# Attention and mixture-of-experts layer: the experts' slots split into a part for three batches and a part for the last

**Profile.** How to read it: one execution, slowest core, us unless ns; L and a number is a source line. 1 busy time by engine, 2 the same in 40 slices (tenths; PEclk the granted TensorE clock), 3 DMA queues, 4 the chain that set the end, 5 groups by cost and what they waited for, 6 DMA issues and landing times. The chain is left out here.

```text
span 694.3 us, 13605 instructions
## 1 busy us (share of the span) xinstructions
PE 573.8 (83%) x5257; PEld 298.6 (43%) x5257; DVE 505.4 (73%) x1032; ACT 369.4 (53%) x535; POOL 236.9 (34%) x282
## 2 busy tenths in 40 slices
PE   3999889998998999999999989986312899999750
PEld 2555423333334333343334333322212888888740
DVE  4666687898998999889889989602687555665527
ACT  4555206566564766556565657584240555666530
POOL 4100001314221312121232123431475568888730
PEclk9999857999999999999999999998555899999985
DMA  6899600201210320113112102010430122222239
GB/s 144 277 306 363 221 0 1 92 32 65 89 61 32 122 63 8 55 61 123 32 61 92 62 31 93 31 30 1 154 119 24 54 77 83 81 78 76 80 106 298
DMA packets 50594, 65.59 MB, mean 94 GB/s; under 512 B 7600, under 2 KB 41520, under 8 KB 50544
## 3 DMA queue, kind: packets, MB, share of 16 engines
q1 hardware_dynamic: 46800, 54.68, 23.8%
q0 software_dynamic: 3744, 10.23, 4.8%
HBM read 41.43 MB, written 21.89 MB: 91 GB/s over the span
## 5 line engine op out<-in xcount | busy, mean ns | idle before, releaser
L608 ACT ACTIVATE arena<-bank 128x1024 f32<-128x1024 f32 (+3 forms) x256 | 211.8, 864 | 161.7 <-PE bank L1044 160.6
L725 DVE TENSOR_REDUCE negmax<-bank 128x1 f32<-128x512 f32 x256 | 159.8, 682 | 7.1 <-PE bank L920 6.6
L1041 PE MATMUL bank<-q_st,k_st 64*128 64x512 f16 (+3 forms) x512 | 117.1, 345 | 2.3 <-ACT arena L608 1.7
L998 PE MATMUL bank<-arena,v_all 128*32 128x512 f32 (+3 forms) x1024 | 116.8, 528 | 1.3 <-POOL arena L517 0.8
L1044 PE MATMUL bank<-maxrow,pick 64*128 64x512 f16 (+3 forms) x512 | 115.3, 340 | 0.0
L920 PE MATMUL bank<-k_st,q_st 64*128 64x512 f16 x256 | 92.2, 398 | 9.1 <-DVE negmax L725 6.3
L516 POOL TENSOR_TENSOR pool_tick<-half_neg 128x1 f32<-128x1 f32 x64 | 12.4, 193 | 232.2 <-ACT arena L608 231.6
L915 PE MATMUL bank<-k_st,q_st 64*128 64x128 f16 (+2 forms) x448 | 59.2, 252 | 3.3 <-DVE wr_lo L710 1.3
L1466 DVE TENSOR_TENSOR h_lo<-h,h_hi 128x512 f16<-128x512 f32 x39 | 27.1, 694 | 47.8 <-ACT h_hi L1289 47.8
L1570 PE MATMUL bank<-xt,w_slot 128*128 128x128 f16 x936 | 61.3, 224 | 0.0
L920 PEld LDWEIGHTS bank<-k_st,q_st 64*128 64x128 f16 x256 | 23.1, 94 | 87.2 <-DVE negmax L725 59.6
(11 more groups left out here) (209 smaller groups left out, 911.7 us busy)
## 6 DMA issues: line engine op xcount, KB each, us to landing
k_dram<-arena SPq DMA_DIRECT2D x32, 256.0 KB, 3.4
q_st<-q_dram SPq DMA_DIRECT2D x16, 512.0 KB, 4.1
k_st<-k_dram SPq DMA_DIRECT2D x16, 512.0 KB, 4.9
q_dram<-arena SPq DMA_DIRECT2D x16, 256.0 KB, 3.3
w_early<-in_L_ffn_w_dram SPq DMA_DIRECT2D x8, 512.0 KB, 3.6
w_in<-in_L_ffn_w_dram SPq DMA_DIRECT2D x8, 512.0 KB, 4.7
arena<-ys_dram SPq DMA_DIRECT2D x8, 512.0 KB, 7.5
arena<-in_x_dram SPq DMA_DIRECT2D x4, 512.0 KB, 4.7
```

What stands on the lines that cost most here:

```text
L608: act.activation(probs[:, u % 4, 2 * pair:2 * pair + 2, 0:n], bank[:, 2 * pair:2 * pair + 2, 0:n], ACT.Exp).then_inc(s_exp, 1)
L725: ins = dve.tensor_reduce(negmax[:, par, q, c:c + 1], bk_, X, ALU.max, negate=True)
L998: last = pe.matmul(bank[32 * j:32 * j + 32, SUM_BANK, q0:T], v_all[:, b if g >= 0 else b - 1, half, kt, h:h + 32], probs[:, kt, j, 0:T - q ...
L1041: pe.matmul(bank[:, j, 0:T - q0], k_st[rows_of(j), g, half, piece, kt * P:(kt + 1) * P], q_st[rows_of(j), g, half, piece, q0:T], start=Tru ...
```

**Timings so far.**

| | before |
|---|---|
| median of 3 runs | 695.54 us |
| profiled execution | 696.0 us |
| its span | 694.3 us |
| PE busy | 573.8 us (83%) |
| DVE busy | 505.4 us (73%) |
| ACT busy | 369.4 us (53%) |
| POOL busy | 236.9 us (34%) |
| row_hot<-count_h,my_row x4 (routing) | 6.8 us |
| DMA_INDIRECT xs and ys_dram, x39 each | 51.5 and 51.1 us |
| w_slot<-arena x39 | 48.4 us |

**Reference program.**

```python
def _L0_xattn_ref(x, cross_input, ...):          # H = 16, D = 16
    q, k, v = heads(x @ Wq + bq), heads(x @ Wk + bk), heads(x @ Wv + bv)
    y = softmax(where(causal, q k^T / 4, -inf)) @ v
    qc, kc, vc = heads(x @ Wcq + bcq), heads(cross_input @ Wck + bck), heads(cross_input @ Wcv + bcv)
    y = y + softmax(qc kc^T / 4) @ vc
    return y.reshape(B, T, C) @ Wp + bp

def _L0_ffn_ref(x, router_w, w1, w2):            # 8 experts, 256 -> 512 -> 256, top 2
    tokens = x.reshape(-1, hidden)
    topk_vals, topk_idx = jax.lax.top_k(tokens @ router_w.T, 2)
    weights = jax.nn.softmax(topk_vals, axis=-1)
    h = gelu(einsum('td,edf->etf', tokens, w1)); out_all = einsum('etf,efd->etd', h, w2)
    return sum(weights * out_all of the two chosen experts)

x = x + tanh(g_xattn[0]) * _L0_xattn_ref(_layernorm(x), ctx_512, ...)
x = x + tanh(g_ffn[0]) * _L0_ffn_ref(_layernorm(x), ...)
```

**Patch.** The tokens are split into two parts: the 12 tiles of batches 0 to 2 and the 4 tiles of batch 3, with a routing, slots, gather and scatter buffers of their own. Since each part rounds up its slots by itself, there are 31 + 15 = 46 slots in place of 39. Part 0 is routed inside the last two steps of the last batch's attention: VectorE's routing at (step, unit) (2, 4), (2, 7), (3, 2), (3, 6), and two more tiles of TensorE, "rank" and "inverse". The last batch's finish and part 1's routing are put between the slots of part 0 and written after fixed slot numbers on each engine. The read-back, weighted sum and store of batches 0 to 2 come in slots 34 to 45; that of batch 3 after the last slot, in two halves. Expert weights are converted in all four batches, one of 16 matrices per step, where before eight were converted in batches 0 and 3 and eight after the attention. The residual of batches 0 to 2 goes to DRAM instead of staying in SBUF, the slots' buffers lie where q, k and v lay, and the slot loop is fully unrolled on every engine. The arithmetic of a slot is unchanged.

```diff
-    x2_dram = nc.dram_tensor("x2_dram", [B * TT * P, 2 * C], F16).ap()
+    N_OF = ((B - 1) * TT, TT)
+    SLOTS_OF = tuple((2 * n * P + NE * (P - 1)) // P for n in N_OF)
+    SLOTS = sum(SLOTS_OF)
+    x2_dram = [nc.dram_tensor(f"x2_dram{p}", [n * P, 2 * C], F16).ap() for p, n in enumerate(N_OF)]
+    ys_dram = [nc.dram_tensor(f"ys_dram{p}", [2 * n * P + m * P, C], F32).ap()
+               for p, (n, m) in enumerate(zip(N_OF, SLOTS_OF))]
+    x1_dram = nc.dram_tensor("x1_dram", [(B - 1) * T, C], F32).ap()
+    x1_rows = x1_dram.rearrange("(b t p) c -> b p t c", t=TT, p=P)
+    def part_of(s):
+        return (0, s) if s < SLOTS_OF[0] else (1, s - SLOTS_OF[0])
...
+                if last:
+                    tiles += {(2, 7): [("rank", 0, 0)], (3, 6): [("inverse", 0, 0)]}.get((g, u), [])
...
+            probs_mem = sb("probs_mem", [P, 8192], F32)
+            probs = probs_mem[:].rearrange("p (a b c) -> p a b c", a=4, b=4)
+            w_hi = carve(probs_mem, 0, [P, CP, C], F16)
+            w_lo = carve(probs_mem, 1280, [P, CP, C], F16)
+            bias_hl = carve(probs_mem, 2560, [P, 2, KT, P], F16)
+            back = carve(probs_mem, 0, [P, 2, 2, TT, C], F32)
+            x1_in = carve(probs_mem, 4096, [P, 2, TT, C], F32)
+            back_late = carve(probs_mem, 6144, [P, 2, TT, C], F32)
...
+            w_slot = carve(qk, 0, [P, RB, 2, 2, W_COLS], F16)
+            v_flat = v_all[:].rearrange("p b w t n -> p (b w t n)")
+            V_WORDS = 2 * TT * VROW
+            h32 = carve(v_flat, 0, [P, 2, FT, P], F32)
...
-                        if first or last:
-                            c = g + (G if last else 0)
-                            wait(sp, s_elo, c)
-                            sp.dma_start(w_early[:].rearrange("p (k n) -> p k n", k=(KT, FT)[c % 2]),
-                                         expert_rows(c)).then_inc(s_wload, 16)
+                        c = b * G + g
+                        wait(sp, s_elo, c)
+                        sp.dma_start(w_early[:].rearrange("p (k n) -> p k n", k=(KT, FT)[c % 2]),
+                                     expert_rows(c)).then_inc(s_wload, 16)
...
-                    sp.dma_start(x1_all[:, bass.ds(b, 1)].rearrange("p a t c -> p (a t) c"), xa[:]).then_inc(s_x1out, 16)
+                    sp.dma_start(x1_rows[b], xa[:]).then_inc(s_x1out, 16)
                 batch(0, True, False)
                 for b in range(1, B - 1):
                     batch(b, False, False)
                 batch(B - 1, False, True)
+                sp.wait_ge(s_rowlo, B + 1)
+                for half, rows in enumerate((rows_hi, rows_lo)):
+                    sp.dma_start(x2_dram[1][:, half * C:(half + 1) * C].rearrange("(t p) n -> p t n", p=P),
+                                 rows).then_inc(s_rowout, 16)
+                def outputs_back(b):
+                    for choice in range(2):
+                        at = choice * N_OF[0] * P + b * T
+                        sp.dma_start(back[:, b % 2, choice], ys_dram[0][at:at + T].rearrange("(t p) c -> p t c", p=P)
+                                     ).then_inc(s_back[b], 16)
+                    sp.dma_start(x1_in[:, b % 2], x1_rows[b]).then_inc(s_back[b], 16)
+                def result(b):
+                    sp.wait_ge(s_acc, 4 * (b + 1))
+                    sp.dma_start(out_rows[b].rearrange("t p c -> p t c"), x1_in[:, b % 2]).then_inc(s_out, 16)
+                for n in range(RB):
+                    sp.wait_ge(s_yout[n], 16 * ((SLOTS_OF[0] + RB - 1 - n) // RB))
                 sp.wait_ge(s_x1out, 16 * (B - 1))
+                outputs_back(0)
+                outputs_back(1)
+                result(0)
+                sp.wait_ge(s_out, 16)
+                outputs_back(2)
+                result(1)
+                result(2)
+                for n in range(RB):
+                    sp.wait_ge(s_yout[n], 16 * ((SLOTS + RB - 1 - n) // RB))
+                for h in range(2):
+                    for choice in range(2):
+                        at = choice * N_OF[1] * P + h * 2 * P
+                        sp.dma_start(back_late[:, choice, 2 * h:2 * h + 2],
+                                     ys_dram[1][at:at + 2 * P].rearrange("(t p) c -> p t c", p=P)).then_inc(s_late[h], 16)
+                for h in range(2):
+                    sp.wait_ge(s_accl, h + 1)
+                    sp.dma_start(out_rows[B - 1, 2 * h:2 * h + 2].rearrange("t p c -> p t c"),
+                                 xa[:, 2 * h:2 * h + 2]).then_inc(s_out, 16)
+                sp.wait_ge(s_out, 16 * (B + 1))
...
+                        if last and g == G - 1:
+                            slots_of_tokens(0)
+                        c = b * G + g
+                        pool.wait_ge(s_ehi, c + 1)
+                        pool.tensor_tensor(we[:, c // 2, c % 2, 1, :], w_early[:], we[:, c // 2, c % 2, 0, :],
+                                           ALU.subtract).then_inc(s_elo, 1)
...
+                def gather(s):
+                    p, at = part_of(s)
+                    if at == 0:
+                        pool.wait_ge(s_rowout, 32 * (B - 1 + p) + 1)
+                        pool.wait_ge(s_inverse[p], 1)
+                    wait(pool, s_st, s - RB + 1)
+                    pool.indirect_dma_start(xs[:, s % RB, :], None, x2_dram[p][:, :],
+                                            bass.IndirectOffsetOnAxis(ap=source[p][:, at:at + 1], axis=0)
+                                            ).then_inc(s_xs[s % RB], 16)
+                def scatter(s):
+                    p, at = part_of(s)
+                    if at == 0:
+                        pool.wait_ge(s_inverse[p], 2)
+                    pool.wait_ge(s_yev, s + 1)
+                    pool.indirect_dma_start(ys_dram[p][:, :], bass.IndirectOffsetOnAxis(ap=target[p][:, at:at + 1], axis=0),
+                                            y_sb[:, s % RB, :], None).then_inc(s_yout[s % RB], 16)
+                for s in range(RB):
+                    gather(s)
+                pool.wait_ge(s_crossed, 1)
+                yg = y[:, :, (G - 1) * 64:G * 64]
+                pool.tensor_tensor(yg, yg, part[:].rearrange("p t j d -> p t (j d)"), ALU.add).then_inc(s_yadd, 1)
+                for s in range(SLOTS):
+                    if s + RB < SLOTS:
+                        gather(s + RB)
+                    scatter(s)
+                    if s == 8:
+                        pool.wait_ge(s_var2, B)
+                        pool.tensor_tensor(rstd[:], var_eps[:], half_neg[:], ALU.pow).then_inc(s_rstd2, 1)
+                    if s == 14:
+                        pool.wait_ge(s_rowhi, B)
+                        pool.tensor_tensor(rows_lo, xn2[:], rows_hi, ALU.subtract).then_inc(s_rowlo, 1)
+                    if s == 25:
+                        slots_of_tokens(1)
...
+                            if last and g == G - 1 and u == 7:
+                                act.wait_ge(s_gap[0], 1)
+                                act.activation(gap_e[0][:], gap[0][:], ACT.Exp).then_inc(s_gexp[0], 1)
+                            if u == 5:
+                                c = b * G + g
...
+                for s in range(SLOTS):
+                    if s + 2 < SLOTS:
+                        turned_rows(s + 2)
+                    if s + 1 < SLOTS:
+                        gelu(s + 1)
+                    output(s)
+                    if s == 2:
+                        act.wait_ge(s_rowout, 32 * (B - 1) + 1)
+                        for a in range(KT):
+                            act.wait_ge(s_step, step_done(f"y{a}"))
+                            act.activation(yt_hi[:, a, :], step_bank(f"y{a}"), ACT.Copy).then_inc(s_ythi, 1)
+                    if s == 13:
+                        for a in range(KT):
+                            act.wait_ge(s_step, step_done(f"x{a}"))
+                            act.activation(x2t[:, 0, a, :], step_bank(f"x{a}"), ACT.Copy).then_inc(s_x2hi, 1)
+                    if s == 14:
+                        act.wait_ge(s_xn2, B)
+                        act.activation(rows_hi, xn2[:], ACT.Copy).then_inc(s_rowhi, 1)
+                act.wait_ge(s_gap[1], 1)
+                act.activation(gap_e[1][:], gap[1][:], ACT.Exp).then_inc(s_gexp[1], 1)
...
+                            if last and g == 2 and u == 4:
+                                best_two(0, 0)
+                                best_two(0, 1)
+                                choose(0)
+                            if last and g == 2 and u == 7:
+                                dve.wait_ge(s_free, ring_index(b, n - 1)[0] + 1)
+                                place_ranks(0)
+                                place_tiles(0)
+                                place_slots(0)
+                                mark(0, 0)
+                            if last and g == 3 and u == 2:
+                                mark(0, 1)
+                                experts_of_slots(0)
+                            if last and g == 3 and u == 6:
```

(203 more changed lines are left out.)

813 lines of the change are left out of this document (316 added, 497 removed).

**Outcome.** New time over old: 0.9628, so faster.

The changed kernel takes 670.12 us (median of 4 runs, 668.75 to 672.93) against 696.57 us (median of 4 runs, 694.41 to 701.61) for the kernel before: ratio 0.9628, 95% interval 0.959 to 0.9667, 26 us faster. The forecast was 667 us, range 653 to 683.

A forecast was written before the change was run, and what follows sets the result against it. The prediction took TensorE to bound attention, then a hole, then GpSimd to set the slots; 52 + 12.5 us gained against 22.7 + 13 us paid gave 665 us of span, 667 us measured, range 653 to 683.

The forecast's parts named there:

- The hole: Between the last product with V (477.6 us) and the first scatter (544.42 us): nearly goes, 52 us gained.
- attention was to end at 486 us: Attention's end: 8 us later, for rank and inverse tiles, eight weight conversions moved into batches, and setup.
- the first scatter was to follow 6.5 us later: Start of the slots: first scatter about 6.5 us after attention ends, at 492.5 us.
- the rows were taken to be gathered before attention ends: Start of the slots: part 0's rows can be gathered before attention ends; no separate size given.
- A row misread: Slots before the change: 38 intervals between scatters from 544.42 to 667.57 us, 123.2 us, 3.24 us each.
- the old tail: After the scatter at 667.57 us in the kernel before: 694.3 - 667.57 = 26.7 us.
- What bounds a slot: Slots: GpSimd almost without slack, 32.34 of 40 us busy; TensorE about 3.0 us a slot, VectorE about 2.0 us.
- Seven more slots: Slots added by the change: 7 x 3.24 = 22.7 us paid, making 45 intervals of 145.8 us.
- Work between the slots: Among the slots: GpSimd's routing work, TensorE's finish and routing, waits at fixed places, read-backs crowding gathers; together 13 us.
- strongest way to end slower: Slots: engines wait in turn, VectorE stretches GpSimd's descriptor writing; 4.0 us mean gives 687 us; slower overall 0.02.
- The tail: After the last scatter: 8 sums in two halves on a quarter of the data, about 14 us, 12.5 us gained.
- The total: Whole kernel: last scatter at 651 us plus 14 us tail, 665 us of span, 667 us measured.

**Why the prediction was right, and which of its steps were off.**

**The main cause.** The change makes the kernel 26 us faster because nearly all of the 66.8 us between the last product of attention and the first scatter of the slots is gone: 11.4 us are left. Behind the last scatter another 11.9 us went; paid for it were 37.7 us more between the scatters, seven slots' worth among them, and 3.7 us in attention. Three parts of the change that shorten the stretch were each measured by a run. Routing three batches' tokens inside the last attention: with this routing put back behind the attention, the stretch was 22.8 us longer and the kernel 17 us slower. The last batch's finish between the slots: with it in one piece ahead of them, the stretch was 19.5 us longer and the kernel 14.6 us slower. The eight weight conversions moved into attention: with them left out of the kernel before, the stretch was 11.5 us shorter. The sum, 53.8 us, lies 1.6 us short of the 55.4 us that went. The parts were taken singly, two from the changed kernel and one from the kernel before, so where they overlap is not shown. Nor is the clock separated from them: TensorE, mostly idle in the old stretch (busy 17.72 of the 57 us from 487 to 544 us), had a granted clock of 0.55 there, and its part of the chain ran at that clock.

**The hole.** The forecast had the first scatter at 492.5 us; it is at 492.69. That agreement is luck, for two terms missed and cancelled: attention was to end at 486 us and ended at 481.3, and the first scatter was to follow 6.5 us later and followed 11.4 us later.

Attention paid 3.7 us for the change, not 8. SyncE's loads of q show where. The fifth is issued at 131.23 us before and 132.12 us after the change, the last at 392.58 and 393.44 us: 0.9 us lies ahead of the fifth, where executions of the same instructions differ by more (130.73 us in the run with the routing put back), and nothing is lost from there to the last, so the weight conversions moved into the middle batches cost nothing that shows, though VectorE was 89% busy there. From the last load to the last product with V it is 85.1 us before, 87.9 us after, and 85.1 us with three batches' routing put back behind the attention: that routing costs the other 2.8 us.

The start of the slots was under-sized because the rows were taken to be gathered before attention ends. The rows' addresses are ready at about 478 us only, so the first gather starts at 478.99 us, 2.3 us before that end. TensorE's program turns two slots' rows ahead of the first slot's product, and it gets the second slot's at 484.28 us only, as the gather for them took GpSimd 1.97 us beside VectorE's copies of weights (479.78 to 482.35 us), where the next two took 0.95 us. Its timeline:

```profile
478.99 1.21 POOL L771 DMA_INDIRECT v_all<-x_dram,source  x1 [1.46 <-DVE target L1234]
...
480.50 1.97 POOL L771 DMA_INDIRECT v_all<-x_dram,source  x1 [0.30 <-issue]
...
484.28 0.41 PE L1672 MATMUL bank<-ident_h,v_all 128*128 128x128 f16 x4 [1.92 <-DMA v_all<-x_dram,source]
...
485.35 2.75 PE L1683 MATMUL bank<-v_all,qk 128*128 128x128 f16 x24
```

The first slot's 24 products of the first layer take 2.75 us, those of the next slot 1.50 us. The forecast had no term for this: TensorE was busy 1.46 of the 4 us from 480 to 484 us, and its granted clock was 0.57 from 484 to 488 us and 1.00 from 488 us on. The kernel before had the same cost, 2.77 and 2.42 us for its first two slots.

**A row misread.** The forecast took the scatter at 667.57 us for the kernel's last. The timeline has one more behind it, at 669.64 us. The chain had shown the 38th, then the queue's own step at 669.41 us and the transfer from 669.64 us on, which belongs to the 39th. So an interval is 125.2 / 38 = 3.30 us, not 3.24, and the old tail 24.7 us, not 26.7; what the tail lost is 11.9 us, not the 12.5 forecast. A count of 39 scatters against the rows would have shown it.

**What bounds a slot.** The forecast named GpSimd, which writes the gathers and scatters and has almost no slack. This held in part. With ScalarE storing each slot's rows in place of GpSimd's scatters the kernel was 17.6 us faster, but 7.8 us of it is one interval, at the read-backs, which fell from 10.64 to 2.87 us. The 32 intervals before it fell from 3.53 to 3.33 us and the 12 behind it from 3.32 to 3.06: GpSimd's load is worth 0.2 to 0.3 us of a slot. TensorE was then busy 36.4 of 40 us from 530 to 570 us, and its own work on a slot without a gap is 2.87 us; what holds the intervals above that was not tried. That relieving GpSimd helps agrees with the Trainium skill, "Perfetto Trace Analysis", section "DMA Optimizations", by which balancing DMAs over the engines that can issue them may help where writing descriptors is the bottleneck.

**Seven more slots.** Forecast 22.7 us. A run with 14 more slots that hold no tokens was 48.9 us slower, 3.5 us a slot; at that price the seven cost 24.5 us.

**Work between the slots.** Beyond the slots' own 3.24 us the forecast put 13 us; measured 162.9 - 45 x 3.24 = 17.1 us, or 14.4 us above the right interval of 3.30. Its make-up was wrong. The largest part is the read-back of batches 0 to 2, one item among several in the forecast: with these reads cut from 512 to 8 KB the kernel was 10.3 us faster; of the profiled executions' difference 7.9 us lie behind the last scatter ahead of the first read-back, and 1.6 us before it, where the reads cannot act. Six of them queued at once hold a gather back until TensorE has stood for 5.6 us; its granted clock is then 0.58 for 5 us, and the next slot's 36 products take 4.9 us in place of 3.0. One interval between scatters is 8.34 us. The finish at its fixed places cost about 3 us. The forecast's strongest way to end slower was that such places would raise the mean interval to 4.0 us; it was 3.62. The rest of the 14.4 us, the last batch's routing between the slots among it, was not measured.

**The tail.** Forecast 14 us, measured 12.8: 2.5 us until the last scatter lands, 4.4 us for the reads, and the sums and stores of half a batch. This is read from the trace; no run changed the tail.

**The total.** The sum is near because errors of opposite sign meet in it: 4.7 us too much for attention and 4.9 us too little for the start of the slots. A span of 665 us was forecast and 668.4 us measured: 4.1 us more between the scatters, 0.2 us more before the first, 1.2 us less in the tail, and the remaining 0.3 us is rounding in the forecast.

**What to carry to other kernels.**

Where a serial chain stands between two stages, price each part of it by the stretch it would leave if it were hidden alone: here 22.8, 19.5 and 11.5 us, against 2.8 us, about 3 us and nothing that shows paid in the places they moved to, and about 24.5 us for the slots that splitting the batch adds. When hidden work brings bulk transfers, look at what they meet: six reads of 512 KB queued together delayed the gathers of another queue and cost about 8 us in all. Spreading their issue is the obvious next change; it was not tried here. When a run takes load off an engine, find in the trace where the gain lies before it is put down to that engine: here nearly half of it was a wait elsewhere. And count the rows: a chain that merges or skips an instance gives the wrong number of intervals.

**What the runs showed of the hardware that was not expected.**

Small VectorE operations can last as long as a GpSimd operation beside them. The kernel before, its timeline:

```profile
506.21 10.58 POOL L1219 TENSOR_TENSOR arena<-w_in,arena 128x1024 f16<-128x1024 f32 x5
506.32 2.08 DVE L1381 CAST top_f<-top_i 128x128 f32<-128x128 uint32 x1
...
508.44 4.24 DVE L1384 TENSOR_TENSOR chosen<-count,top_f 128x128 f32<-128x128 f32 x2
```

While GpSimd ran `arena<-w_in,arena` (2143 ns in the median), VectorE's 128x128 cast took 2085 ns and its compare 2157 ns; with the conversions left out, 228 and 288 ns. The run left out ScalarE's half of the conversions and the loads with GpSimd's, but the durations are those of GpSimd's operation and not of ScalarE's (1.06 us). With the second compare and a cast to bf16 of 2092 ns behind it, four such operations took 8.4 us, and in the kernel before they lay on the path. "SBUF — State Buffer" of the Trainium skill, section "SBUF: two separate sides", has the two engines share a pair of ports: a GpSimd operation, or a VectorE operation in a 2-port mode or (beside a GpSimd operation that reads SBUF) with two inputs from SBUF, holds it for the whole instruction, and the other waits. The durations near 2.1 us agree with that.

The conversions did not show this price in attention, where VectorE reads mostly from PSUM: mid attention VectorE was busy 27.15 of 30 us after and 26.69 before, and between SyncE's fifth load of q and its last, 261.3 us after and 261.4 us before, no time was lost.

Fewer DMA requests from GpSimd also removed the wait on the read-backs: with the scatters off GpSimd the interval at that place was 2.87 us, where the changed kernel had 10.64 us from eviction to eviction, though all read-backs kept their size. The gather that the changed kernel waits for is issued at 601.69 us, 1.3 us before the first read-back (602.95 us); with the scatters off GpSimd the same slot's gather is issued at 588.03 us, 5.9 us before it (593.91 us). That lead is the likely reason; it was not tried by itself.
